# Moving a 4-column copy from ScalarE to GpSimd in a four-layer vision network, and rewriting the order of all steps

## The chip, the cores and the metric

One Trainium2 chip, all 8 cores. Each core runs the same program on its own eighth of the images; nothing is exchanged. The time is that of the slowest core, in device microseconds. Five engines of a core take part: TensorE (PE, with its weight loads as PEld), VectorE (DVE), ScalarE (ACT), GpSimd (POOL) and SyncE (SP, which here only issues DMAs). Each runs its own instruction stream in order; they meet at semaphores.

## The reference

64 images of 3 x 224 x 224. Everything is f32 except the last block's quantized weights and activations.

```python
h = patches(x) @ W.T                                  # 196 tokens of 192 per image
h = h + fastweight(ln(h))     # 8 heads of 64, decay 0.95; writes come from image 0 alone
h = h + gelu(ln(h) @ Win.T + b) @ Wout                # hidden 768
h = h + mamba(ln(h))          # I=384 channels, N=16 states, conv of 4
#   dt = softplus(...);  state = exp(A*dt)*state + dt*B*u;  y = sum_n state*C
#   y = (y + u*D) * silu(gate);  out = y @ out_proj
h = h + bitlinear(silu(gate)*up)                      # int8 activations, ternary weights, 512
```

The mamba state runs along the 196 tokens of each image, for 384 x 16 channel-state pairs. This recurrence is the largest part of the work.

## The kernel before

A core has 8 images in two groups of four (g). A group's tokens are laid out as 7 tiles of 112 (28 tokens of each of 4 images), taken in pairs p = 0..3: tiles 0-1, 2-3, 4-5 and 6.

*Setup* builds, from image 0, the matrices of the fast-weight layer: x0tok, x0 statistics, x0tr, then k0, v0 and the gates, the products a and b, transposes trab 0..13 (each turned into rows by ScalarE's arow and VectorE's brow), and the running sums m 0..5. *Quant* takes the mean absolute value of the last block's weights (qsum 0 and qsum 1 on ScalarE) and rounds them. *Front* (g, p) does for one pair: the load of its patches (xload), the embedding (tok, one step per tile), layer norm, fast-weight layer (sc, mask, ao, asum, h1), the hidden layer (hid, gelu, fo, h2), and the third norm and transpose (tr3, turn3).

*Mixer, rows, gate, scan* are the mamba layer. There are four passes s, a first half (even s, tiles 0-3, 112 tokens per image, so 448 columns) and a second half (odd s, tiles 4-6, 84 tokens, 336 columns) for each group. A pass has 48 units, 3 channel blocks by 16 states. A unit is: exp (ScalarE, into one of 3 PSUM banks), dbu (VectorE, input times B into one of 5 state buffers), scan (VectorE), cmul (GpSimd, state times C), ssum (TensorE, accumulates over the 16 states in PSUM). dbu of unit i waits for ssum of unit i - 5, which frees its buffer. In a first-half pass, ext copies the last column of each of the unit's four images (128 x 4) out of the state buffer ahead of cmul, which multiplies in place; in the second-half pass ins puts it back in as the scan's start. *Back* (g, p) is the out projection and the quantized block up to the store.

The order of the work is written out by hand: the table AT (line 161 on) holds for each of 42 streams the place of each of its steps among all 2135, and schedule() sorts them. Each engine's block walks that one list and issues its own steps, so a step's place decides what stands ahead of it in its engine's queue. Waits on semaphores are in the step itself (done(...)). PSUM banks are handed out by Plan, which follows the same list. SyncE walks it too, and the loads of weights are tied to steps of it:

```python
elif name == "xload":                                  # SyncE, line 437
    if p >= 2: sp.wait_ge(*done("tok", g, p - 2))      # buffer free: last tile's tok of that pair
    sp.dma_start(xst[...], xt[g, :, a:b])
    if (g, p) == (0, 1): load(begun[1], ...)           # fast-weight layer's six weights
    elif (g, p) == (0, 3):
        load(begun[3], ...); load(rates_loaded, ...)   # mixer's weights
        load(begun[4], [qraw, qraw2, identb, gin, gout, wop])   # last block's
```

The first qsum waits for all of begun[4] (line 777), k0 for all of begun[1], and so does VectorE's wgr (line 934), the copy of the gate weights. ScalarE's queue issues the loads of mask, decp, wfi and wfo at the very start.

Of the kernel before, what the change touches and what calls it, by code (L numbers as in the profile page):

```python
# [5 lines left out]
ALU = mybir.AluOpType  # L6
ACT = mybir.ActivationFunctionType
# [38 lines left out]
UNITS = IC * N  # L46
# [101 lines left out]
def streams():  # L148
# [13 lines left out]
    setup=[0, 1, 16, 25, 26, 27, 30, 33, 39, 43, 37, 44, 50, 53, 55, 58, 49, 64, 56, 60, 54, 57, 61, 52, 67, 59, 63, 68, 71, 62, 66, 70, 73, 65, 69, 78, 81, 72, 75, 80, 83, 74, 77, 82, 85, 76, 79, 84, 87, 90, 93, 86, 89, 92, 95, 88, 91, 96, 98, 99, 100, 103, 105, 108, 113, 102, 107, 109, 106, 110, 111, 117, 120, 112, 115, 116, 114, 118, 123, 128, 132, 119, 122, 126, 121, 125, 127, 133, 137, 124, 129, 130, 131, 134, 135, 141, 145, 136, 139, 140, 138, 142, 143, 144, 147, 180, 184, 203, 214, 217, 218],  # L162
    quant=[161, 166, 169, 185, 163, 172, 174, 176, 177, 178, 181, 187, 189, 194, 197, 201],
    front00=[2, 9, 10, 14, 15, 17, 20, 28, 31, 35, 40, 97, 101, 148, 151, 152, 153, 155, 157, 159, 167, 175, 182, 186, 191, 190, 195, 193, 200, 204, 206, 208, 210, 213, 222, 223, 225, 234, 238],
    back00=[1254, 1258, 1266, 1272, 1291, 1298, 1311, 1318, 1342, 1374, 1379, 1390, 1420, 1428, 1444, 1452, 1457, 1465, 1577, 1587, 1599, 1618, 1644, 1662, 1606, 1625, 1636, 1643, 1668, 1682, 1656, 1697, 1707, 1709, 1715, 1722, 1725, 1730, 1735, 1744, 1748],
    front01=[3, 11, 13, 18, 21, 22, 23, 32, 34, 41, 46, 146, 149, 150, 156, 158, 160, 165, 168, 171, 173, 183, 188, 198, 209, 207, 212, 211, 215, 219, 221, 226, 227, 230, 231, 232, 233, 237, 240],
    back01=[1279, 1283, 1294, 1375, 1383, 1387, 1395, 1415, 1398, 1480, 1555, 1560, 1572, 1588, 1639, 1673, 1677, 1683, 1701, 1714, 1726, 1733, 1738, 1754, 1752, 1761, 1772, 1781, 1840, 1848, 1786, 1852, 1861, 1863, 1892, 1898, 1918, 1927, 1934, 1976, 1984],
    front02=[12, 24, 29, 38, 42, 45, 47, 48, 51, 94, 104, 154, 164, 228, 235, 236, 241, 242, 248, 251, 257, 261, 271, 274, 278, 287, 301, 294, 308, 315, 325, 377, 383, 424, 433, 436, 443, 445, 452],
    back02=[1361, 1370, 1391, 1422, 1487, 1492, 1496, 1504, 1501, 1566, 1576, 1597, 1690, 1694, 1719, 1724, 1769, 1773, 1777, 1790, 1798, 1808, 1847, 1862, 1834, 1844, 1853, 1857, 1888, 1973, 1866, 1977, 1985, 1991, 1995, 2001, 2007, 2011, 2014, 2018, 2021],
    front03=[19, 162, 179, 192, 196, 199, 202, 205, 216, 220, 224, 229, 239, 244, 245, 246, 250, 252, 256, 267, 293, 306, 360, 366, 365, 370, 376, 384, 389, 437, 442, 446, 451, 455, 459, 467, 473],  # L170
    back03=[1512, 1573, 1582, 1590, 1593, 1604, 1743, 1619, 1764, 1766, 1774, 1782, 1792, 1796, 1802, 1805, 1830, 1858, 1867, 1887, 1891, 1897, 1981, 1902, 1983, 1989, 1999, 2004, 2008, 2017, 2019, 2023, 2032, 2036],
    front10=[36, 297, 298, 324, 461, 466, 474, 476, 483, 516, 553, 572, 596, 604, 621, 629, 635, 643, 652, 655, 662, 669, 673, 678, 686, 685, 699, 697, 704, 713, 720, 725, 726, 730, 738, 740, 745, 751, 757],
    back10=[1689, 1710, 1747, 1758, 1762, 1765, 1767, 1775, 1779, 1784, 1803, 1814, 1824, 1828, 1835, 1843, 1850, 1855, 1889, 1896, 1904, 1909, 1913, 1990, 1980, 1987, 1998, 2005, 2015, 2024, 2012, 2026, 2037, 2040, 2045, 2049, 2052, 2058, 2063, 2066, 2068],
# [100 lines left out]
def program(nc, xt, x0t, w_tok, w_key, w_query, w_value, w_outt, w_gate, ffn_in, ffn_out,  # L274
# [4 lines left out]
    with ExitStack() as ctx:  # L279
# [459 lines left out]
        def _(act):  # L739
            for dst, src in ((mask[:], mask_c), (decp[:], decp_c), (wfi[:], ffn_in), (wfo[:], ffn_out)):  # L740
                act.dma_start(dst, src).then_inc(begun[2], 16)
            for name, *key in order:
# [114 lines left out]
                elif name == "exp":  # L857
# [7 lines left out]
                    if i % UNITS < RATES:  # L865
                        act.wait_ge(*done("dAzero", s, i % UNITS))
                    else:
                        for w in emptied(name, i):
                            act.wait_ge(*w)
                    act.activation(carried(ps(name, i), s)[:, :, 1:], images(dt[:, c, :], s), ACT.Exp, scale=amat[:, c, n:n + 1]).then_inc(sems[name], 1)  # L870
                elif name == "ext":

                    i, = key
                    s = i // UNITS
                    act.wait_ge(*done("scan", i))
                    act.activation(carry[:, i % UNITS, :], carried(st[:, i % STBUF, :], s)[:, :, LEN[0]], ACT.Copy).then_inc(sems[name], 1)  # L876
                elif name == "ins":
# [482 lines left out]
```

## Time and profile before

| | us |
|---|---|
| three runs, median (lowest to highest) | 582.51 (582.38 to 582.67) |
| the profiled execution | 581.76 |
| its span, slowest core (core 3) | 580.0 |
| spans of the 8 cores | 574.1 to 580.0 |
| VectorE, TensorE, ScalarE, GpSimd busy | 436.4, 444.2, 382.3, 287.0 |

The span runs from the first to the last instruction of a core. A busy time is the union of an engine's instructions; waits on semaphores and the issuing of DMAs are not in it. A row of instructions names the source line, the engine, the operation, the tile written and those read, and the shape. ssm_mem is the memory of the mamba layer (and of setup's inputs, which it overlays), front_mem that of front and back, and bank is PSUM. What ended an idle time (the releaser) is inferred from semaphores.

### The profile page before, as it was taken

The page shows a single profiled execution, that of the slowest core. Times are in us where ns is not written, and L with a number is a line of the kernel's source. Part 1 is how long each engine was busy: PE and PEld are TensorE (multiplying, and loading weights), DVE is VectorE, ACT ScalarE, POOL GpSimd, SP SyncE. Part 2 cuts the span into 40 slices and gives each one's busy share as a digit, 9 for nine tenths or more (in the row PEclk, how much of TensorE's full clock was granted, in tenths as well). Part 3 has the DMA queues.
Part 4 walks back from the last instruction along what each step waited for, and adds up shares of the span by engine and source line. Part 5 has one row for each costly group of instructions (what it writes and reads, how often), then busy time and mean ns, then how long its engine had stood idle before and what let it go on. Part 6 is the DMA issues. An engine that isn't in the chain of part 4 may idle for free. (4 is left out here: it accounts for less than half of the span.)

```text
span 580.0 us, 6876 instructions; the slowest of 8 cores (574.1 to 580.0 us)
## 1 busy us (share of the span) xinstructions
PE 444.2 (77%) x1941; PEld 305.2 (53%) x1941; DVE 436.4 (75%) x855; ACT 382.3 (66%) x767; POOL 287.0 (49%) x447
## 2 busy tenths in 40 slices
PE   0728999999686987988888889869686685767644
PEld 0718899958554634755555466636242352333423
DVE  0020547250799999868989989998999999999775
ACT  0113436269984789859687987776999998674422
POOL 0010002120357466645563747666587857787753
PEclk9978999999897998999989879996889887768755
DMA  8535301007920004420000880000373000000001
GB/s 231 172 91 115 87 1 49 1 0 223 284 77 2 0 29 118 143 96 1 1 1 1 252 260 0 2 1 1 96 190 100 0 1 12 1 0 13 18 12 31
DMA packets 18104, 39.30 MB, mean 68 GB/s; under 512 B 3617, under 2 KB 13505, under 8 KB 17970
## 3 DMA queue, kind: packets, MB, share of 16 engines
q1 hardware_dynamic: 17568, 37.58, 22.8%
q10 hardware_dynamic: 498, 1.29, 0.7%
q8 instruction: 16, 0.26, 0.2%
q14 instruction: 22, 0.18, 0.1%
HBM read 37.45 MB, written 1.40 MB: 67 GB/s over the span
## 5 line engine op out<-in xcount | busy, mean ns | idle before, releaser
L1247 POOL TENSOR_TENSOR ssm_mem<-ssm_mem 128x448 f32<-128x448 f32 (+1 forms) x192 | 181.6, 960 | 134.6 <-ACT ssm_mem L876 87.5
L686 PE MATMUL bank<-ssm_mem,ident 128*128 128x448 f32 (+1 forms) x384 | 169.3, 563 | 36.6 <-POOL ssm_mem L1247 27.3
L1110 DVE TENSOR_TENSOR_SCAN ssm_mem<-bank,ssm_mem 128x452 f32<-128x452 f32 (+1 forms) x192 | 179.9, 965 | 5.7 <-ACT bank L870 3.6
L686 PEld LDWEIGHTS bank<-ssm_mem,ident 128*128 128x128 f32 x384 | 73.2, 211 | 104.7 <-POOL ssm_mem L1247 65.1
L870 ACT ACTIVATE bank<-ssm_mem,amat 128x448 f32<-128x448 f32 (+1 forms) x192 | 109.6, 582 | 17.8 <-DVE ssm_mem L1110 16.1
L1098 DVE TENSOR_TENSOR ssm_mem<-bank,ssm_mem 128x448 f32<-128x448 f32 (+1 forms) x192 | 100.6, 548 | 9.3 <-PE bank L686 8.9
L583 PE MATMUL bank<-wtok,front_mem 128*112 128x192 f32 x168 | 34.1, 368 | 32.7 <-DMA front_mem<-in_xt 31.3
L870 ACT ACT_TABLE_LOAD x40 | 51.3, 1283 | 0.7
L583 PEld LDWEIGHTS bank<-wtok,front_mem 128*112 128x112 f32 x168 | 31.9, 204 | 33.6 <-issue 20.4
L1004 DVE BATCH_NORM_STATS2 stats<-h 112x6 f32<-112x192 f32 x42 | 13.1, 348 | 43.5 <-ACT h L786 35.4
L659 PE MATMUL bank<-xT,winp 96*128 96x448 f32 (+1 forms) x96 | 38.5, 537 | 8.1 <-ACT ssm_mem L823 3.4
L803 ACT ACTIVATE xln<-h,small 112x192 f32<-112x192 f32 x42 | 20.9, 537 | 30.1 <-POOL small L1211 30.0
L630 PE MATMUL bank<-xT,wfi 96*128 96x224 f32 (+1 forms) x192 | 37.4, 344 | 2.7 <-ACT front_mem L812 1.8
L1210 POOL TENSOR_TENSOR small<-small,nhalf 112x2 f32<-112x2 f32 (+1 forms) x24 | 16.5, 687 | 46.1 <-DVE small L1021 46.1
L630 PEld LDWEIGHTS bank<-xT,wfi 96*128 96x128 f32 x192 | 34.0, 196 | 7.5 <-issue 4.1
L640 PE MATMUL bank<-wfo,front_mem 128*112 128x192 f32 x168 | 31.0, 341 | 8.4 <-ACT front_mem L812 8.3
L876 ACT ACTIVATE ssm_mem<-ssm_mem 128x4 f32<-128x4 f32 x96 | 18.0, 199 | 27.1 <-DVE ssm_mem L1110 26.7
L640 PEld LDWEIGHTS bank<-wfo,front_mem 128*112 128x112 f32 x168 | 28.6, 185 | 11.7 <-ACT front_mem L812 11.0
L659 PEld LDWEIGHTS bank<-xT,winp 96*128 96x128 f32 x96 | 18.8, 204 | 24.2 <-issue 14.1
L1225 POOL TENSOR_TENSOR h<-h,xln 112x384 f32<-112x384 f32 (+1 forms) x8 | 7.2, 896 | 37.5 <-DVE xln L1047 37.4
L1061 DVE SCALAR_TENSOR_TENSOR ssm_mem<-bank,cw,ssm_mem 128x336 f32<-128x336 f32 (+3 forms) x36 | 22.1, 618 | 3.9 <-ACT ssm_mem L823 3.1
L714 PE MATMUL bank<-qwi,front_mem 96*112 96x512 bf16 x56 | 20.7, 507 | 4.4 <-ACT front_mem L888 2.3
(155 smaller groups left out, 723.5 us busy)
## 6 DMA issues: line engine op xcount, KB each, us to landing
ssm_mem<-rows_scratch SPq DMA_DIRECT2D x16, 896.0 KB, 12.9
ssm_mem<-rows_scratch SPq DMA_DIRECT2D x16, 672.0 KB, 4.9
front_mem<-in_xt SPq DMA_DIRECT2D x6, 672.0 KB, 18.2
out_tiles<-h SPq DMA_DIRECT2D x6, 168.0 KB, 2.1
ssm_mem<-in_q_in SPq DMA_DIRECT2D x1, 768.0 KB, 5.9
front_mem<-in_xt SPq DMA_DIRECT2D x2, 336.0 KB, 18.7
ssm_mem<-in_x0t SPq DMA_DIRECT2D x1, 588.0 KB, 4.8
wfi<-in_ffn_in ACTq DMA_DIRECT2D x1, 582.0 KB
```

The lines of the kernel that those rows point to most:

```text
L583: mm = pe.matmul(ps(name, g, p)[0:TT, (j - a) * D:(j - a + 1) * D], xst[:, 2 * (p % 2) + j - a, k, :], wtok[:, k, :], start=k == 0, stop=k ...
L630: mm = pe.matmul(ps(name, g, p, k)[:, m * w:(m + 1) * w], wfi[0:kk, e, hc * 128:(hc + 1) * 128], xT[0:kk, e, a * TT:b * TT], start=e == 0, ...
L640: mm = pe.matmul(ps(name, g, p)[0:TT, (j - a) * D:(j - a + 1) * D], gT[:, hc, (j - a) * TT:(j - a + 1) * TT], wfo[:, hc, :], start=hc == 0 ...
L659: mm = pe.matmul(to, winp[:, e, cc * 128:(cc + 1) * 128], tile_columns(e, a, b), start=e == 0, stop=e == 1)
L686: pe.matmul(images(bank[:, YBANK, :], s), ident[:], carried(st[:, i % STBUF, :], s)[:, :, 1:], start=n == 0, stop=n == N - 1).then_inc(sem ...
L714: mm = pe.matmul(ps(name, g, j, half)[0:TT, :], qT[:, e, j * TT:(j + 1) * TT], qwi[:, e, half * FH:(half + 1) * FH], start=e == 0, stop=e ...
L803: ins = act.activation(to[:, j, :], h[:, g, j, :], ACT.Identity, scale=one(RSTD, j, of), bias=one(SHIFT, j, of))
L870: act.activation(carried(ps(name, i), s)[:, :, 1:], images(dt[:, c, :], s), ACT.Exp, scale=amat[:, c, n:n + 1]).then_inc(sems[name], 1)
L1061: dve.scalar_tensor_tensor(to, past, cw[:, c, m:m + 1], to, ALU.mult, ALU.add).then_inc(sems[name] if m == HALO - 1 else conv_step, 1)
L1098: dve.tensor_tensor(carried(st[:, i % STBUF, :], s)[:, :, 1:], images(bank[:, UBANK, :], s), images(bc[:, 0, n, :], s), ALU.mult).then_inc ...
L1110: dve.tensor_tensor_scan(st[:, i % STBUF, 0:n], bank[:, i % RATES, 0:n], st[:, i % STBUF, 0:n], 0.0, ALU.mult, ALU.add).then_inc(sems[name ...
L1247: pool.tensor_tensor(part, part, images(bc[:, 1, n, :], s), ALU.mult).then_inc(sems[name], 1)
```

## The change

The step ext leaves ScalarE's block and enters GpSimd's, as a tensor_scalar with factor 1.0. In the third pass it also waits for the second pass's ins of the same place in the carry buffer, which both share. The table AT is new in all 42 streams: every engine's steps stand in another order. What each step computes is unchanged.

```diff
-                elif name == "ext":
-                    i, = key
-                    s = i // UNITS
-                    act.wait_ge(*done("scan", i))
-                    act.activation(carry[:, i % UNITS, :], carried(st[:, i % STBUF, :], s)[:, :, LEN[0]], ACT.Copy).then_inc(sems[name], 1)
...
+                elif name == "ext":
+                    i, = key
+                    s = i // UNITS
+                    pool.wait_ge(*done("scan", i))
+                    if s:
+                        pool.wait_ge(*done("ins", i - UNITS))
+                    pool.tensor_scalar(carry[:, i % UNITS, :], carried(st[:, i % STBUF, :], s)[:, :, LEN[0]], 1.0, None, ALU.mult).then_inc(sems[name], 1)
```

From the new AT (place in the whole list, old and new; lower is earlier):

| step | engine | old | new |
|---|---|---|---|
| tok 0 1 2, tok 0 1 3 | TensorE | 11, 13 | 47, 75 |
| x0tok | TensorE | 16 | 7 |
| k0 0 | TensorE | 44 | 28 |
| tok 0 2 4, tok 0 2 5 | TensorE | 24, 29 | 159, 169 |
| xload 0 3 | SyncE | 19 | 127 |
| b 7, a 7 | TensorE | 88, 92 | 73, 60 |
| trab 0, trab 4, m 0 | TensorE | 96, 112, 108 | 78, 83, 93 |
| qsum 0, qsum 1 | ScalarE | 163, 172 | 77, 84 |
| arow 0, arow 1 | ScalarE | 98, 103 | 82, 87 |
| dtp 0 2 | TensorE | 280 | 283 |
| tok 1 0 0, hid 0 2 1 | TensorE | 297, 287 | 234, 275 |
| h2, stats3, minus3 of pair 0 2 | VectorE | 377, 383, 433 | 308, 310, 312 |
| the first scan (scan 0) | VectorE | 323 | 332 |
| the last scan (scan 191) | VectorE | 1970 | 1914 |

In both orders SyncE has nothing between xload 0 2 and xload 0 3, and xload 0 2 waits for tok 0 0 1. Behind scan 191, VectorE has 19 more steps in the new order: peak4, rcp4 (two), round4 (two steps, three instructions), qx (two), y2 (six), peak5 (three), rcp5, round5 and q2. No step that stood behind it stands ahead of it now.

## Rows read from the trace of the kernel before

**Rows 1.** The page, busy time, share of the span and instructions of each engine.
```profile
PE 444.2 (77%) x1941; PEld 305.2 (53%) x1941; DVE 436.4 (75%) x855; ACT 382.3 (66%) x767; POOL 287.0 (49%) x447
```

**Rows 2.** Windows between milestones: stretch, length, busy per engine (instructions), clock, DMA.
```profile
71.40:134.40 63.00, 62.16 (x390) 53.56 (x391) 30.64 (x85) 30.01 (x59) 9.65 (x18) 1.00 0.04 13
134.40:153.00 18.60, 14.15 (x77) 13.08 (x76) 5.33 (x13) 18.22 (x22) 0.00 (x0) 0.95 1.00 268
528.90:580.00 51.10, 28.27 (x137) 18.63 (x136) 35.84 (x86) 16.27 (x32) 31.46 (x81) 0.61 0.07 21
153.00:580.00 427.00, 328.70 (x1222) 201.44 (x1220) 385.84 (x708) 318.83 (x650) 273.38 (x411) 0.86 0.18 55
```

**Rows 3.** Timeline of the opening, VectorE and TensorE: start, duration, instruction.
```profile
40.87 0.69 DVE L935 COPY ssm_mem<-ssm_mem 96x1024 f32<-96x1024 f32 x1 [5.06 <-DMA ssm_mem<-in_w_outt]
44.65 6.21 PE L583 MATMUL bank<-wtok,front_mem 128*112 128x192 f32 x24 [12.60 <-DMA front_mem<-in_xt]
52.35 8.20 PE L525 MATMUL bank<-ssm_mem 96*128 96x196 f32 x48 [0.38 <-ACT ssm_mem L745]
...
65.74 1.49 PE L535 MATMUL bank<-ssm_mem 64*96 64x196 f32 x12
```

**Rows 4.** Timeline of SyncE's DMA issues, opening.
```profile
24.28 4.23 SPq L447 DMA_DIRECT2D front_mem<-in_xt  x2
...
30.86 13.79 SPq L435 DMA_DIRECT2D wdt<-in_w_dt  x1
44.69 3.27 SPq L435 DMA_DIRECT2D wdt<-in_b_dt  x3
...
53.98 0.43 SPq L435 DMA_DIRECT2D wop<-in_w_op  x1
```

**Rows 5.** DMA issues of wop: count, size, median us from issue to landing.
```profile
wop<-in_w_op SPq DMA_DIRECT2D x1, 288.0 KB, 7.6
```

**Rows 6.** Windows of four microseconds in the opening.
```profile
36.00:40.00 4.00, 0.00 (x0) 0.00 (x0) 0.00 (x0) 0.86 (x2) 0.00 (x0) 0.50 0.06 26
44.00:48.00 4.00, 3.35 (x11) 3.22 (x12) 0.00 (x0) 0.00 (x0) 0.00 (x0) 0.50 0.14 42
```

**Rows 7.** Timeline of TensorE behind dtp 0 2: a hid step, four embedding steps.
```profile
135.17 1.79 PE L630 MATMUL bank<-xT,wfi 96*128 96x224 f32 x8
...
138.52 7.96 PE L583 MATMUL bank<-wtok,front_mem 128*112 128x192 f32 x48
```

**Rows 8.** Timeline of ScalarE: arow 0, qsum 0, qsum 1.
```profile
68.58 0.33 ACT L766 ACTIVATE ssm_mem<-bank 112x192 f32<-112x192 f32 x1 [0.76 <-PE bank L546]
...
79.91 1.90 ACT L778 ACTIVATE ssm_mem<-ssm_mem 96x2048 f32<-96x2048 f32 x1
...
91.96 0.83 ACT L781 ACTIVATE ssm_mem<-ssm_mem 128x768 f32<-128x768 f32 x1
```

**Rows 9.** Groups by line and form: busy, mean ns, idle before and its releasers.
```profile
L1247 POOL TENSOR_TENSOR ssm_mem<-ssm_mem 128x448 f32<-128x448 f32 x96 | 101.0, 1067 | 94.1 <-ACT ssm_mem L876 87.5 <-issue 3.1 <-DVE ssm_mem L1110 2.9
L1110 DVE TENSOR_TENSOR_SCAN ssm_mem<-bank,ssm_mem 128x452 f32<-128x452 f32 x96 | 101.0, 1081 | 1.0 <-ACT bank L870 1.0
...
L870 ACT ACT_TABLE_LOAD x40 | 51.3, 1283 | 0.7
...
L1098 DVE TENSOR_TENSOR ssm_mem<-bank,ssm_mem 128x448 f32<-128x448 f32 x96 | 56.3, 608 | 7.8 <-PE bank L686 7.4
...
L876 ACT ACTIVATE ssm_mem<-ssm_mem 128x4 f32<-128x4 f32 x96 | 18.0, 199 | 27.1 <-DVE ssm_mem L1110 26.7
...
L1158 DVE SCALAR_TENSOR_TENSOR front_mem<-bank,small_b,front_mem 112x512 f32<-112x512 f32 x14 | 10.4, 742 | 4.6 <-ACT front_mem L897 4.6
...
L1230 POOL TENSOR_SCALAR ssm_mem<-ssm_mem,cvec 128x4 f32<-128x4 f32 x6 | 1.9, 310 | 4.4 <-DVE ssm_mem L1069 4.4
```

**Rows 10.** Two lines of VectorE: instructions, durations in ns as min/median/max.
```profile
L1110 DVE TENSOR_TENSOR_SCAN ssm_mem<-bank,ssm_mem x192: 831/965/1099, 153.0 to 528.0; 128x452 f32<-128x452 f32 x96, 128x340 f32<-128x340 f32 x96
...
L1148 DVE TENSOR_SCALAR front_mem<-front_mem,small_b x14: 302/713/2646, 413.3 to 560.7; 112x192 f32<-112x192 f32 x14
```

More of the change, by code:

```diff
@@ new lines @@
+    quant=[167, 170, 206, 215, 77, 84, 143, 146, 147, 148, 149, 152, 155, 158, 161, 165],
+    front00=[8, 14, 15, 16, 17, 20, 21, 22, 23, 24, 25, 86, 95, 150, 154, 156, 157, 160, 162, 164, 168, 174, 179, 189, 196, 195, 198, 197, 201, 204, 205, 207, 210, 213, 216, 218, 219, 223, 232],
+    back00=[1285, 1290, 1296, 1298, 1303, 1306, 1311, 1316, 1389, 1355, 1402, 1406, 1442, 1458, 1467, 1477, 1486, 1532, 1568, 1574, 1586, 1604, 1613, 1690, 1589, 1618, 1632, 1648, 1661, 1699, 1658, 1704, 1718, 1723, 1727, 1737, 1740, 1745, 1763, 1838, 1850],
@@ new lines @@
+    front01=[26, 47, 75, 90, 92, 97, 99, 108, 110, 129, 132, 145, 151, 153, 163, 166, 171, 172, 173, 177, 181, 185, 191, 200, 208, 202, 209, 203, 212, 217, 220, 224, 226, 227, 228, 229, 233, 236, 238],
+    back01=[1299, 1304, 1310, 1312, 1318, 1349, 1380, 1390, 1394, 1453, 1461, 1464, 1478, 1480, 1481, 1671, 1685, 1688, 1917, 1922, 1931, 1935, 1939, 1950, 1925, 1929, 1933, 1937, 1944, 1953, 1952, 1960, 1965, 1967, 1970, 1972, 1975, 1978, 1982, 1984, 1988],
+    front02=[29, 159, 169, 175, 180, 182, 183, 184, 188, 211, 221, 225, 231, 237, 240, 241, 244, 253, 254, 256, 260, 263, 266, 267, 273, 275, 279, 284, 296, 301, 302, 308, 310, 311, 312, 313, 314, 331, 430],
@@ new lines @@
+    front13=[323, 944, 974, 984, 987, 1003, 1009, 1021, 1047, 1064, 1086, 1132, 1142, 1160, 1171, 1174, 1177, 1183, 1185, 1191, 1218, 1228, 1232, 1243, 1246, 1256, 1248, 1264, 1272, 1280, 1283, 1288, 1292, 1297, 1302, 1333, 1339],
+    back13=[1964, 2035, 2040, 2044, 2048, 2051, 2056, 2055, 2059, 2065, 2069, 2074, 2077, 2083, 2090, 2094, 2096, 2097, 2103, 2107, 2109, 2115, 2118, 2113, 2121, 2123, 2124, 2126, 2127, 2129, 2130, 2132, 2133, 2134],
+    mixer0=[239, 243, 245, 249, 242, 247, 248, 255, 246, 252, 257, 262, 271, 276, 277, 278, 281, 282, 294, 280, 292, 300, 305, 283, 299, 306, 315],
@@ new lines @@
+    rows0=[285, 286, 287, 288, 289, 291, 293, 295],
+    gate0=[250, 258, 251, 261, 259, 264],
+    scan00=[319, 316, 2, 320, 321, 332, 337, 339, 343, 318, 3, 325, 322, 335, 342, 345, 352, 317, 4, 327, 324, 341, 349, 353, 359, 5, 336, 326, 344, 350, 358, 363, 6, 346, 328, 362, 366, 367, 372, 354, 348, 364, 370, 374, 379, 356, 357, 368, 377, 380, 383, 365, 373, 376, 382, 385, 392, 369, 375, 381, 389, 404, 410, 378, 386, 391, 394, 409, 418, 384, 388, 393, 398, 415, 423, 387, 397, 400, 421, 425, 433, 395, 403, 408, 424, 431, 438, 402, 417, 420, 442, 448, 456, 405, 426, 432, 446, 454, 465, 412, 429, 437, 452, 463, 470, 474, 479],
@@ new lines @@
+    mixer1=[458, 466, 469, 490, 472, 482, 514, 522, 489, 494, 524, 529, 548, 559, 563, 564, 571, 574, 686, 699, 577, 588, 590, 695, 702, 836, 846, 860, 904, 910],
+    rows1=[587, 622, 632, 646, 653, 684, 698, 724],
+    gate1=[528, 539, 854, 886, 890, 978],
+    scan10=[708, 685, 692, 704, 714, 728, 731, 751, 696, 738, 712, 719, 741, 746, 755, 718, 739, 726, 732, 745, 750, 780, 740, 742, 735, 748, 759, 781, 743, 747, 736, 753, 765, 784, 756, 752, 757, 763, 768, 786, 764, 758, 766, 772, 774, 805, 788, 762, 782, 791, 795, 809, 789, 767, 785, 793, 798, 812, 794, 779, 787, 797, 804, 816, 802, 796, 800, 803, 807, 822, 810, 801, 811, 815, 821, 830, 813, 819, 820, 825, 834, 841, 817, 824, 823, 833, 839, 844, 827, 829, 837, 842, 848, 862, 831, 835, 840, 847, 856, 863, 874, 1315, 1372],
```

68 lines of the change are left out of this document (26 added, 42 removed).

## The prediction

> **What bounds the kernel now.** I read the page first: VectorE is busy 436.4 of 580.0 us, more than ScalarE or GpSimd, and TensorE's 444.2 is high too [rows 1]. An average over stages says little, so the next view was the windows, cut at milestones: the first product that builds the attention map (step m 0) starts at 71.4, the last projection of the first mixer (dtp 0 2) at 134.4, the first scan at 153.0, and the last scan ends at 528.9 [rows 2]. From 71.4 to 134.4 TensorE is busy 62.16 of 63.00 us: the opening is bound by TensorE. From 153 on it is VectorE: 385.84 busy of 427.00, so 41.2 idle, of which 15.3 lie in the 51.1 us after the last scan and 25.9 before it. So the time is the first scan's start, plus VectorE's queued work, plus its idle time, and each part of the change is priced by which of these three it moves.
>
> Third, the timeline of the opening, because the diff writes a new order there. TensorE takes the third pair's embedding at 44.65, as soon as its patches are there, and k0 0 only at 52.35. VectorE's copy of the gate weights (wgr, which waits for all attention weights) runs at 40.87, so k0 could have run then [rows 3]. SyncE's timeline shows the loads that hang on an order: the load of the fourth pair (end of the 4.23 us entry, issued about 28.1) and behind it, in the same queue, all mixer and FFN weights to wop at 53.98 [rows 4]. The issue table gives the landing: 7.6 us after issue for wop [rows 5].
>
> **The change, part by part.** *The new place of two steps in the opening.* xload 0 3 waits until the embedding of the second pair's last tile (tok 0 1 3) is done. In the old order that is TensorE's fourth step, in the new one it stands behind the attention products, just ahead of trab 0. At the same time ScalarE's qsum 0 moves from behind arow 11 to ahead of arow 0, and qsum 0 waits for the whole last group of weights, which SyncE issues behind xload 0 3. So in the new kernel:
> - k0 0 can start when the attention weights are there, at 40.9 [rows 3]. TensorE's clock is then down: the windows show 0.50 (1.2 GHz) granted at 36 to 40 with TensorE idle, and still 0.50 at 44 to 48 although it works [rows 6]; two embedding steps took 6.21 there [rows 3], four took 7.96 at full clock [rows 7], so the cold start cost 6.21 - 3.98 = 2.2. I charge 2 us for the cold start.
> - From k0 0 to the end of the b products took 52.35 to 67.23, 14.9 us [rows 3]. The new order has the same steps with tok 0 1 2 and tok 0 1 3 among them, 2 x 1.99 [rows 7]. So tok 0 1 3 ends at 40.9 + 2 + 14.9 + 4.0 = 61.8, where it ended at 28.1 before.
> - From there SyncE issues. From the fourth pair's load (28.1) to wdt (30.86) is 2.8; wdt's own 13.79 was a held-up queue, otherwise an issue takes about 0.5; from b_dt (44.69) to wop (53.98) is 9.3 [rows 4]. That is 12.6, and 7.6 for wop to land [rows 5]: 82.0. In the old kernel wop was there at 61.6 and qsum 0 at 79.91 did not wait.
> - qsum 0 takes 1.90, arow 0 0.33 [rows 8], qsum 1 0.83 and arow 1 0.33 [rows 8]; with two accumulator reads and the handovers to VectorE's brow 1 I make it 4.0: m 0, which waits for arow 1, starts at 86.0 instead of 71.4. TensorE has only five trab steps and sc 0 0 (about 3 us) to do between 61.8 and 86.
>
> *TensorE's work from m 0 to dtp 0 2.* In the old order 62.2 busy [rows 2]. Comparing the two orders, the new one puts these between m 0 and dtp 0 2 that stood before m 0 or behind dtp 0 2: three embedding steps (3 x 1.99), hid 0 2 1 (1.79) [rows 7], and two transpose steps (0.6 each, my estimate: four small transposes in a third of a hid step's time), and takes trab 4 (0.3, estimate in the same way) out. That is 62.2 + 6.0 + 1.8 + 1.2 - 0.3 = 70.9, plus 0.8 idle as before and 2 for a second cold start after some 20 us of waiting. dtp 0 2 starts at 86.0 + 70.9 + 0.8 + 2 = 159.7, not 134.4. From dtp 0 2 to the first scan it was 18.6, a chain through ScalarE (18.2 busy) and the rows' load; the new order has as much TensorE work in it and puts h2 and norm3 of the third pair ahead, so I keep 18.6. **First scan at 178.3, 25.3 us later.**
>
> *The copy (ext), moved to GpSimd.* ScalarE loses 96 activations of 18.0 us and the 26.7 it waited ahead of them; GpSimd's multiply sat idle 87.5 us until ScalarE's copy came [rows 9]. GpSimd gets 96 tensor_scalar of 128x4. The nearest row is the one of that shape with a column as scalar, 1.9 us for six, 310 ns; other small ones run at some 0.2, so 19 to 30 us, in stretches where GpSimd is a bit over half busy (the multiply takes 1067 ns where VectorE's scan alone takes 1081, and dbu comes on top) [rows 9]. It fits beside VectorE, and the chain scan, copy, multiply, sum loses one handover. On the path it is worth nothing directly, since VectorE seldom waited for that chain; its price, if the cover were gone, is bounded by the same 30 us. In the passes with the copy, VectorE waited 7.4 us ahead of dbu for ssum to free a state buffer [rows 9]: I take 2 us of that back.
>
> Here a rule bears. The scan's duration is 831 to 1099 ns over both widths while GpSimd is active half of the time; round4's tensor_scalar, all operands in SBUF, runs from 302 to 2646 [rows 10]. The Trainium skill (SBUF — State Buffer, Who interferes with whom) says that a VectorE instruction with two SBUF inputs or in a 2-port mode is fully blocked by a GpSimd instruction that reads SBUF, and one with at most one SBUF input is not. By that rule the 96 copies leave dbu and scan alone (each has one operand in PSUM), and the trace agrees. A blanket reading (every copy blocks VectorE once) would add up to 30 us; I take none.
>
> *The order after the first scan.* Counting function changes in ScalarE's two orders gives 96 table loads before and 88 after; at 1283 ns [rows 9] that is 10.3 us off ScalarE, in an engine that the scans rarely wait for (1.0 us in the first-half passes [rows 9]). Between the last scan and the end the new order leaves VectorE more: 19 steps stand behind scan 191 that stood ahead of it (six y2 at 742 ns [rows 9], three peak5, three round4 instructions at a median of 713 [rows 10], one round5 pair, one q2 and small ones), 13 to 15 us. The work is the same in sum, and the tail, which held 35.84 busy in 51.1, gets filler for its gaps: from 15.3 idle I take 8. The body's 25.9 go to 22 with the copy and the tables. **Idle 30 instead of 41.2**; bounds: 22 (half of the body's idle and tail's idle gone) and 41 (nothing given back).
>
> VectorE's work behind the first scan: 385.84 less h2, stats3, aggr3 and minus3 of the third pair, which now stand ahead, about 2.2: 383.6.
>
> *The sum.* 178.3 + 383.6 + 30 = 591.9 span. The profiled execution took 581.76 with a span of 580.0, so 1.8 lie around it, and the median of the runs shown, 582.51, lies 0.75 above it: 594.5 us.
>
> *What the skill says of the wait for the attention weights.* The DMA share is 0.06 at 36 to 40, when the weights are still on their way [rows 6]: one sixteenth, one engine at work. DMA: Bandwidth & Descriptors (the Trainium skill, Why a DMA increments its semaphore by 16 and not by 1) says that the engines used are the largest number up to 16 that divides the slowest dimension; wfi has 97 rows, so it goes to one engine. The trace agrees. By that rule nothing in the change could bring k0 ahead of 40.9.
>
> **Rivals.**
> 1. *The weights are there when qsum 0 asks* (faster). Place: ScalarE's queue ahead of arow 0. For it: the loads themselves need 13 us of issue and were done 7.6 after the last. If ScalarE did not wait, m 0 would start about 66 without a second cold start, and the same sum gives 572.5. The point from which it decides: m 0 at 74 gives 582.5, so the weights would have to land by 70, eight after tok 0 1 3, less than the issuing alone takes. Against it: the wait of xload 0 3 is in the code. 4 in 100.
> 2. *The stall is there, but the new order gives it back.* Idle behind the first scan down to 18 or less of 41.2: 582 or below. For it: ScalarE had 27 us of waiting for the scan and 10 us of table loads that go. Against it: only 7.4 us of VectorE's idle time was for ssum in the passes that the copy is in, and the last chain, one pair's steps in turn through four engines, leaves gaps that nothing fills. 7 in 100.
> 3. *The stall is there and the rest gets worse.* The copies delay the multiply on GpSimd, or ScalarE's loads bunch where VectorE needs exp (from scan 47 to scan 72 the new order has 13 table loads and the old 6, 16.7 us of loads against 7.7 in a stretch of some 45). Place: VectorE waiting for exp or dbu in the body. With 12 us more idle than before, 53, the sum gives 617.5; it passes my range at idle 42. 9 in 100.
>
> **How the numbers follow.** My case has 80 in 100. Its terms: landing 4 us sooner to 2 later, cold starts 0 to 4, idle 22 to 41: 583 to 606. The rest lies outside, 11 below and 9 above, so this is also the range of 8 in 10. What a measurement here can tell is about 0.2%, 1.2 us. Faster than 581.3: rival 1 and most of rival 2, 0.09. Within: 0.03, the rest of rival 2 and the edge of my case. Slower: 0.88.
>
> **What would show it.** In the new profile: the first DMA issue of winp at about 62 instead of 28.5; ScalarE idle until qsum 0 at about 82 with a DMA named as releaser; TensorE idle some 18 us ahead of the transposes' products at 86, its clock at 0.5 there; first scan near 178; table loads 88; the copies on GpSimd at 0.2 to 0.3 us; VectorE idle behind the first scan near 30. The forecast is wrong if qsum 0 runs before 70, or if the first scan starts before 165, or if VectorE's idle time behind it leaves 20 to 42.

## The result and the profile after

The changed kernel takes 602.61 us (median of 4 runs, 600.97 to 603.99) where the kernel before takes 582.44: ratio 1.0349, interval 1.0320 to 1.0378. It is slower by 20.2 us. The profiled execution has its slowest core (core 7) at a span of 602.1 us. In some executions the cores of one die show a lower granted clock and the time is some per cent longer; such executions are left out of every time given here, and the traces of e7 and e8, which are of such executions, are read at a core that was not slowed.

The same cuts as in [rows 2] come first, in windows of the changed kernel (stretch, length, busy per engine with instructions, clock, DMA share, GB/s). The first runs from m 0 to dtp 0 2, the second to the first scan, the third to the end of the last scan, the fourth is the rest, the fifth the last two together.

```profile
86.90:159.70 72.80, 71.30 (x438) 62.27 (x439) 33.07 (x98) 30.43 (x63) 12.89 (x22) 0.98 0.07 20
159.70:178.30 18.60, 12.71 (x73) 11.46 (x71) 6.85 (x20) 18.39 (x25) 0.89 (x2) 0.93 0.83 241
178.30:536.50 358.20, 293.23 (x1027) 180.54 (x1028) 332.13 (x595) 272.62 (x491) 248.04 (x401) 0.88 0.20 64
536.50:602.10 65.60, 37.19 (x179) 23.72 (x177) 46.90 (x108) 26.31 (x53) 44.88 (x105) 0.61 0.06 17
178.30:602.10 423.80, 330.42 (x1204) 204.26 (x1204) 379.03 (x701) 298.93 (x544) 292.92 (x505) 0.84 0.18 57
```

And the one of the kernel before that [rows 2] lacks, from its first scan to the end of its last:

```profile
153.00:528.90 375.90, 300.43 (x1086) 182.81 (x1084) 349.99 (x623) 302.55 (x618) 241.91 (x331) 0.90 0.20 60
```

The first scan starts at 178.3 instead of 153.0: 25.3 us. From the first scan to the end of the last it is 358.2 against 375.9, and VectorE's idle time in that stretch has not moved, 26.1 against 25.9 (358.20 - 332.13, 375.90 - 349.99). It is shorter because VectorE is busy 17.9 us less in it. Behind the last scan it is 65.6 against 51.1: VectorE busy 46.90 of it, idle 18.7 against 15.3, and GpSimd busy 44.88 against 31.46. The three changes, +25.3, -17.7 and +14.5, are the 22.1 us by which the two spans differ.

The opening is in three views. SyncE's DMA issues (start, duration, what), which answer to [rows 4]; ScalarE's timeline with the first qsum and arow 0, which answers to [rows 8]; and the wait ahead of it:

```profile
23.64 39.29 SPq L447 DMA_DIRECT2D front_mem<-in_xt  x2
62.98 0.43 SPq L435 DMA_DIRECT2D winp<-in_w_inp  x1
...
75.49 0.78 SPq L435 DMA_DIRECT2D wop<-in_w_op  x1
```

```profile
83.13 1.91 ACT L778 ACTIVATE ssm_mem<-ssm_mem 96x2048 f32<-96x2048 f32 x1 [24.29 <-DMA wop<-in_w_op]
...
85.03 0.31 ACT L766 ACTIVATE ssm_mem<-bank 112x192 f32<-112x192 f32 x1
```

```profile
ACT ssm_mem L778 <- DMA wop<-in_w_op: 24.3, 1, 24.3
```

winp leaves at 62.98 instead of 28.55 (the 39.29 us entry is one load issued and the next one held back until tok 0 1 3 was done), wop at 75.49 instead of 53.98. It lands 7.6 us later, as before [rows 5], and qsum 0 runs at 83.13 after 24.3 us in which ScalarE waited for that very load. arow 0, whose data had been there since 62.7, comes behind it at 85.03 instead of 68.58. TensorE shows what it costs, with tok 0 1 3 and the first two m steps in its timeline, and then the windows of 4 us that follow:

```profile
60.37 2.20 PE L583 MATMUL bank<-wtok,front_mem 128*112 128x192 f32 x12
...
86.92 2.85 PE L555 MATMUL bank<-front_mem,ssm_mem 112*96 112x192 f32 x8 [21.10 <-DVE front_mem L951]
...
90.56 1.47 PE L555 MATMUL bank<-front_mem,ssm_mem 112*96 112x192 f32 x8
```

```profile
84.00:88.00 4.00, 1.08 (x4) 1.00 (x5) 1.94 (x6) 3.41 (x10) 0.00 (x0) 0.50 0.01 2
88.00:92.00 4.00, 4.00 (x24) 3.72 (x23) 2.19 (x10) 1.53 (x4) 0.88 (x2) 0.72 0.00 0
```

The clock granted to TensorE is 0.50 at 84 to 88, after 21 us without work, and 0.72 on average in the four after; m 0 took 2.85 us, the second m step, the same eight matmuls 3.6 us later, 1.47. The last view is the groups by line and form that answer to [rows 9]:

```profile
L1249 POOL TENSOR_TENSOR ssm_mem<-ssm_mem 128x448 f32<-128x448 f32 x96 | 101.1, 1061 | 7.4 <-POOL ssm_mem L1238 0.4
...
L1104 DVE TENSOR_TENSOR_SCAN ssm_mem<-bank,ssm_mem 128x452 f32<-128x452 f32 x96 | 101.1, 1083 | 1.3 <-ACT bank L870 0.7
...
L1092 DVE TENSOR_TENSOR ssm_mem<-bank,ssm_mem 128x448 f32<-128x448 f32 x96 | 56.2, 610 | 11.1 <-PE bank L686 10.8
...
L870 ACT ACT_TABLE_LOAD x36 | 46.2, 1283 | 0.6
...
L1238 POOL TENSOR_SCALAR ssm_mem<-ssm_mem 128x4 f32<-128x4 f32 x96 | 22.6, 237 | 42.6 <-DVE ssm_mem L1104 42.1
```

GpSimd's multiply waits 7.4 us in the first-half passes instead of 94.1. The copy takes 237 ns there, and now the copy waits for the scan, 42.6 us. VectorE's dbu stands idle 11.1 us, 10.8 of it for ssum, not less than the 7.8 before.

### The profile page after: what moved, and what is told of

Read it like the earlier page. It is cut to its first block and busy times, and to the rows that moved or that the text cites. A ratio compares the mean times of both kernels' runs of the same rounds, so it can differ in the third digit from the quotient of the medians.

```text
span 602.1 us, 6918 instructions; the slowest of 8 cores (595.5 to 602.1 us)
## 1 busy us (share of the span) xinstructions
PE 453.0 (75%) x1941; PEld 313.5 (52%) x1941; DVE 430.9 (72%) x855; ACT 362.5 (60%) x663; POOL 309.0 (51%) x543
## 5 line engine op out<-in xcount | busy, mean ns | idle before, releaser
L686 PE MATMUL bank<-ssm_mem,ident 128*128 128x448 f32 (+1 forms) x384 | 171.6, 568 | 42.2 <-POOL ssm_mem L1249 31.4
L1238 POOL TENSOR_SCALAR ssm_mem<-ssm_mem 128x4 f32<-128x4 f32 x96 | 22.6, 237 | 42.6 <-DVE ssm_mem L1104 42.1
L630 PE MATMUL bank<-xT,wfi 96*128 96x224 f32 (+1 forms) x192 | 39.2, 362 | 1.2 <-ACT front_mem L812 1.0
L630 PEld LDWEIGHTS bank<-xT,wfi 96*128 96x128 f32 x192 | 36.4, 213 | 7.0 <-issue 4.2
L583 PE MATMUL bank<-wtok,front_mem 128*112 128x192 f32 x168 | 31.5, 342 | 1.9 <-issue 1.9
L640 PE MATMUL bank<-wfo,front_mem 128*112 128x192 f32 x168 | 29.0, 327 | 3.3 <-ACT front_mem L812 3.3
L583 PEld LDWEIGHTS bank<-wtok,front_mem 128*112 128x112 f32 x168 | 28.7, 186 | 3.3 <-issue 3.1
L640 PEld LDWEIGHTS bank<-wfo,front_mem 128*112 128x112 f32 x168 | 27.1, 177 | 6.0 <-ACT front_mem L812 4.5
L555 PE MATMUL bank<-front_mem,ssm_mem 112*96 112x192 f32 x48 | 9.8, 361 | 21.1 <-DVE front_mem L951 21.1
L497 PE MATMUL bank<-ident,xln 112*96 112x112 f32 x84 | 13.3, 282 | 14.9 <-ACT xln L803 6.3
L1055 DVE SCALAR_TENSOR_TENSOR ssm_mem<-bank,cw,ssm_mem 128x336 f32<-128x336 f32 (+3 forms) x36 | 22.1, 618 | 1.2 <-ACT ssm_mem L823 0.3
```

The source lines that it names most:

```text
L583: mm = pe.matmul(ps(name, g, p)[0:TT, (j - a) * D:(j - a + 1) * D], xst[:, 2 * (p % 2) + j - a, k, :], wtok[:, k, :], start=k == 0, stop=k ...
L630: mm = pe.matmul(ps(name, g, p, k)[:, m * w:(m + 1) * w], wfi[0:kk, e, hc * 128:(hc + 1) * 128], xT[0:kk, e, a * TT:b * TT], start=e == 0, ...
L640: mm = pe.matmul(ps(name, g, p)[0:TT, (j - a) * D:(j - a + 1) * D], gT[:, hc, (j - a) * TT:(j - a + 1) * TT], wfo[:, hc, :], start=hc == 0 ...
L686: pe.matmul(images(bank[:, YBANK, :], s), ident[:], carried(st[:, i % STBUF, :], s)[:, :, 1:], start=n == 0, stop=n == N - 1).then_inc(sem ...
L1055: dve.scalar_tensor_tensor(to, past, cw[:, c, m:m + 1], to, ALU.mult, ALU.add).then_inc(sems[name] if m == HALO - 1 else conv_step, 1)
L1238: pool.tensor_scalar(carry[:, i % UNITS, :], carried(st[:, i % STBUF, :], s)[:, :, LEN[0]], 1.0, None, ALU.mult).then_inc(sems[name], 1)
```

## The experiments

Each ratio is to the kernel before on the same chip; the 602.61 us of the changed kernel are those of the section above. Stretches are read from each one's trace, at its slowest core where no other is named. A helper in the spliced orders takes the head of one order and the rest of the other (X, Y and CUT stand for what each experiment puts there):

```python
first, then = arrange(X), arrange(Y)
head = first[:first.index(CUT)]
return head + [step for step in then if step not in set(head)]
```

**The opening alone** (e2_new_opening).

```diff
+ X = NEW, Y = OLD, CUT = ("scan", 0); the copy stays on ScalarE
```

> The kernel before with the new order up to the first scan and the old order for all that is left; the copy stays on ScalarE. Theory: first scan at 178, then the old 427 us less what the new opening did ahead: span 605, time 606, ratio 1.040. Rival (the opening's 25 us are partly given back behind the first scan, since VectorE finds more ready): 590 to 598.

Measured: 606.26 us, ratio 1.0417 (1.0384 to 1.0451). First scan at 178.5, last at 555.5, 377.0 us from the one to the other where the kernel before takes 375.1. The late start alone costs 24.5 us, and nothing behind it gives any back: the rival falls.

**The old opening with the new rest** (e1_old_opening).

```diff
+ X = OLD, Y = NEW, CUT = ("scan", 0); the copy on GpSimd
```

> The changed kernel with the old order up to the first scan and the new order for all that is left; the copy on GpSimd. Theory (the loss is the late start; what follows costs the same as in the changed kernel): first scan at 153 as before, 424 us from there to the end, span 577, time 579, ratio to the kernel before 0.994. Rival (the rest of the new order only ran that well because the late start gave it ready data and finished fronts): first scan at 153 but more than 430 us behind it, time 586 or more. Rival (the new rest is itself the loss): 590 or more.

Measured: 584.9 us, ratio 1.0052 (1.0031 to 1.0072). Between the theory and the rival: the first scan is at 158.6, not 153. VectorE's timeline at the seam:

```profile
156.89 0.56 DVE L1087 TENSOR_TENSOR h<-bank,h 112x384 f32<-112x384 f32 x1 [3.59 <-PE bank L692]
...
158.57 3.07 DVE L1156 TENSOR_TENSOR_SCAN ssm_mem<-bank,ssm_mem 128x452 f32<-128x452 f32 x3
```

The scan stands behind h2 of the third pair, which the new order had placed ahead of the first scan; here it waits 3.6 us for TensorE's fo. That is a cost of my seam. From the first scan on it is 425.6 us against 423.8 in the changed kernel, so the stretch behind the scan does not depend on the late start. With 5.6 us of seam taken off, an old opening with the new rest would be at some 579.3, no worse than the kernel before (my subtraction, not a run).

**The copy alone** (e3_copy_only).

```diff
+ order = arrange(OLD); the copy on GpSimd
```

> The old order throughout, only the copy moved from ScalarE to GpSimd. Theory (the copy is off the path that sets the end): GpSimd gains 22 us of busy time, its wait for ScalarE's copy (87 us before) goes, VectorE's idle behind the first scan stays within 3 us of 41; time 580 to 584, ratio 0.996 to 1.003. Rival (it costs: the multiply comes later on GpSimd, ssum frees the state buffers later): 590 or more. Rival (it pays): 576 or less, because dbu no longer waits for ssum.

Measured: 578.18 us, ratio 0.9941 (0.9923 to 0.9960): 3.6 us less. The groups by line and form of this kernel (L1142 is dbu, L1288 the copy):

```profile
L1142 DVE TENSOR_TENSOR ssm_mem<-bank,ssm_mem 128x448 f32<-128x448 f32 x96 | 56.5, 611 | 9.5 <-PE bank L736 9.1
...
L1288 POOL TENSOR_SCALAR ssm_mem<-ssm_mem 128x4 f32<-128x4 f32 x96 | 22.0, 231 | 65.0 <-DVE ssm_mem L1154 64.2
```

The copy costs GpSimd 22.0 us and the time falls all the same, so the first rival falls. The second is wrong as well in its reason: dbu's wait for ssum is 9.5 us, more than the 7.8 of [rows 9]. The gain is less than it named and slightly more than the theory's. In the trace the stretch from the first to the end of the last scan is as before (mean of the eight cores 373.9 us against 374.4), and what differs is the end. Behind the last scan a core of either kernel takes one of two times: 51.1 to 51.3 us on six cores of the kernel before and 48.5 or 48.6 on two, against 51.3 on one core here, the slowest, and 48.4 to 48.6 on seven. What makes the two times is read under e10. That the copy's move brings this about, and not chance in the two executions, is not shown.

**The copy back on ScalarE, new order** (e9_copy_back).

```diff
- pool.tensor_scalar(carry[...], ..., 1.0, None, ALU.mult)
+ act.activation(carry[...], ..., ACT.Copy)      # at the places of the new order
```

> The changed kernel with the copy back on ScalarE, at the places that the new order gives it. Theory (moving the copy to GpSimd gains some 3.5 us in any order, as it did alone): 605 to 608, ratio 1.039 to 1.044, like the kernel with the new opening alone. Rival (the new order is laid out for the copy on GpSimd, and ScalarE's queue holds it up): 612 or more. Rival (the copy's place is indifferent in this order): 601 to 604.

Measured: 605.68 us, ratio 1.0397 (1.0379 to 1.0416), 3.1 us above the changed kernel, whose interval ends at 1.0378. The copy's move is worth about the same in both orders, and the new order does not hang on it. It is not worth it in the same place: here the end is the same (65.5 to 65.8 us behind the last scan on every core of both), and the stretch from the first to the end of the last scan grows from 357.1 to 359.9 us, mean of the eight cores. This kernel and that of e2 have the new opening and ScalarE's copy in common and differ in the order behind the first scan alone; 605.68 and 606.26 us, with intervals that overlap, say that the new order there neither gives nor costs.

**The two embedding steps early** (e4_toks_early).

```diff
+ moved = [("tok", 0, 1, 2), ("tok", 0, 1, 3)]   # new order, directly behind ("tok", 0, 0, 1)
```

> The changed kernel with two steps moved: the embedding of the second pair's two tiles stands directly behind that of the first pair, so that the fourth pair's load and all weights behind it are issued at about 26 us instead of 60. Theory (ScalarE's wait for the last weight ahead of arow 0 is the loss): the weights land near 62 to 64, arow 0 runs at 64 to 66, m 0 at 66 to 68, first scan at 156 to 160, time 580 to 585, ratio 0.996 to 1.005. Rival (the setup's new order is bound by TensorE or by something else in it, and ScalarE's wait covers it): first scan at 170 or later, time 595 or more.

Measured: 583.4 us, ratio 1.0036 (1.0016 to 1.0057). Two steps moved take 19 of the 20 us back (18 by the ratios), and the first scan comes 19.0 us sooner. ScalarE's timeline (L832 is qsum 0, L820 arow):

```profile
63.18 1.91 ACT L832 ACTIVATE ssm_mem<-ssm_mem 96x2048 f32<-96x2048 f32 x1 [5.43 <-DMA wop<-in_w_op]
...
65.09 0.31 ACT L820 ACTIVATE ssm_mem<-bank 112x192 f32<-112x192 f32 x1
```

qsum 0 still waits, 5.4 us, and arow 0 runs at 65.09 instead of 85.03. m 0 is at 67.0, dtp 0 2 at 140.7, the first scan at 159.3. The 6.3 us that it stays behind the kernel before are the rest of the opening's order: the embedding and hid steps that it puts ahead of dtp 0 2.

**The sums late, the loads late** (e8_qsum_late).

```diff
+ moved = [("qsum", 0), ("qsum", 1), ("qtot",), ("qmean",), ("qfloor",), ("qinv",)] + ...   # and qw, directly behind ("fo", 0, 0, 1)
```

> The changed kernel with the sums and the rounding of the last block's weights (qsum, qtot, qmean to qw) moved behind the first fo step, and the embedding of the second pair left late, so that the weights still land near 83 us. Theory (what cost was ScalarE's queue held by qsum 0 ahead of arow 0): arow 0 at 63, m 0 at 65 to 67, first scan at 157 to 161, time 581 to 586. Rival (the late loads cost by themselves, since something else needs them: the mixer's weights, the fourth pair, the rates): first scan at 165 or later, time 590 or more.

Measured: 586.96 us, a single run, so without an interval, and 1 us above the theory's range. ScalarE at core 0, and TensorE's window from m 0 to dtp 0 2:

```profile
60.98 0.99 ACT L820 ACTIVATE ssm_mem<-bank 112x192 f32<-112x192 f32 x3 [4.12 <-PE bank L600]
...
93.24 1.90 ACT L832 ACTIVATE ssm_mem<-ssm_mem 96x2048 f32<-96x2048 f32 x1
```

```profile
63.70:140.50 76.80, 70.98 (x440) 62.73 (x439) 33.28 (x95) 33.04 (x64) 11.24 (x22) 0.96 0.23 52
```

tok 0 1 3 ends near 61 and wop leaves at 73.2, nearly as late as in the changed kernel (75.5), yet arow 0 runs at 60.98, m 0 at 63.7 and the first scan at 159.2. The rival falls: the late loads by themselves did not hold the first scan. What cost was the queue: one step that waits, ahead of one that could run. The 76.8 us to dtp 0 2 hold 5.8 idle, more than the 1.5 of the changed kernel: 5.4 of them are one wait of TensorE, at 103.0, for h2 on VectorE, which stands behind the rounding of the weights (102.3 to 107.9) that this edit put there.

**GpSimd's share of the end** (e5_gain_narrow) and **VectorE's share of the end** (e6_dve_narrow), both the changed kernel with work left out:

```diff
- pool.tensor_tensor(y2[:, j, :], y2[:, j, :], gout[:], ALU.mult)
+ pool.tensor_tensor(y2[:, j, 0:64], y2[:, j, 0:64], gout[:, 0:64], ALU.mult)        # e5
...
- dve.tensor_reduce(one(PEAK2, j, small_b), y2[:, j, :], ...)
+ dve.tensor_reduce(one(PEAK2, j, small_b), y2[:, j, 0:64], ...)                     # e6, round5 likewise
```

> The changed kernel with gain5 on GpSimd over 64 of its 512 columns (the gain of the last block's hidden features is left out for the others). Twelve of its 14 instructions lie behind the last scan, 15.5 us of GpSimd's 44.9 there; they shrink to some 0.3 us each, so GpSimd has 12 us less to do. Theory (behind the last scan the new order is bound by GpSimd): the stretch behind the last scan shrinks by 7 to 11 us from 65.6, time 592 to 596. Rival (that stretch is bound by VectorE's 46.9 us or by the chain of one pair): it shrinks by 0 to 3 us, time 599 to 603.

> The changed kernel with peak5 and round5 on VectorE over 64 of their 512 columns (the rest of the maximum and of the rounding is left out). Behind the last scan VectorE has some 10 us less of its 46.9. Theory (GpSimd binds there): the stretch behind the last scan shrinks by 1 to 5 us, of which half lies in the last pair's own chain, time 598 to 602. Rival (VectorE binds there): it shrinks by 7 to 10 us, time 592 to 596.

Measured: 592.49 us for the first (ratio 1.0219, 1.0179 to 1.0260), 599.34 for the second (1.0321, 1.0298 to 1.0345). Their windows behind the last scan, the first one's and then the second one's:

```profile
532.40:589.70 57.30, 34.82 (x179) 23.18 (x177) 41.07 (x107) 25.98 (x53) 33.90 (x105) 0.66 0.07 19
```

```profile
533.80:596.90 63.10, 36.35 (x179) 23.37 (x177) 38.49 (x107) 26.20 (x53) 44.16 (x105) 0.65 0.06 17
```

With 11.0 us less of GpSimd (33.90 against 44.88) the stretch falls from 65.6 to 57.3. With 8.4 less of VectorE (38.49 against 46.90) it falls to 63.1. Per microsecond of its engine the first cut is worth 0.76, the second 0.30. The first is not clean: with GpSimd's multiplies narrow VectorE's busy time falls too, from 46.90 to 41.07, with the same instructions (the last section shows how). At 0.30 per us that accounts for some 1.7 of the 8.3 us (my estimate), and the rest is GpSimd's. The chain followed back from the last instruction agrees: behind the last scan it holds 29.6 us of GpSimd's instructions and 7.9 right behind them in the changed kernel, and 6.3 and 1.7 with the first cut. GpSimd binds there.

**The same in the old order** (e10_old_gain_narrow).

```diff
- pool.tensor_tensor(y2[:, j, :], y2[:, j, :], gout[:], ALU.mult)
+ pool.tensor_tensor(y2[:, j, 0:64], y2[:, j, 0:64], gout[:, 0:64], ALU.mult)        # in the kernel before
```

> The kernel before with gain5 on GpSimd over 64 of 512 columns (the gain of the others is left out), the same cut that took 10 us off the changed kernel. Six of the 14 instructions lie behind its last scan, 7.9 us. Theory (only the new order's longer tail is bound by GpSimd; the rest of the old kernel is bound by VectorE): 578 to 581, 1 to 3 us less, of which the last pair's own two or three gain5 steps are most. Rival (GpSimd binds the old tail as well): 573 to 576.

Measured: 575.58 us, ratio 0.9884 (0.9867 to 0.9902). Its window behind the last scan:

```profile
526.50:573.30 46.80, 28.40 (x137) 18.73 (x136) 31.49 (x86) 16.27 (x32) 25.78 (x81) 0.63 0.08 23
```

The expectation missed: 6.5 us less, not 1 to 3. The stretch falls from 51.1 to 46.8 with 5.7 us less of GpSimd, 0.75 per microsecond, the same number as in the new order but not the same cause. VectorE's busy time there falls as well, from 35.84 to 31.49 with the same 86 instructions, and the trace shows where. The lines are VectorE's round4 (L1148) and GpSimd's gain5 (L1283) in the kernel before, on core 3 and then on core 0:

```profile
552.15 2.50 POOL L1283 TENSOR_TENSOR front_mem<-front_mem,gout 112x512 f32<-112x512 f32 x2
552.22 2.54 DVE L1148 TENSOR_SCALAR front_mem<-front_mem,small_b 112x192 f32<-112x192 f32 x2
```

```profile
549.25 0.54 DVE L1148 TENSOR_SCALAR front_mem<-front_mem,small_b 112x192 f32<-112x192 f32 x2
549.83 1.47 POOL L1283 TENSOR_TENSOR front_mem<-front_mem,gout 112x512 f32<-112x512 f32 x1
```

Where gain5 starts 0.07 us ahead of round4, the two round4 instructions take 1303 and 1315 ns; on cores 0 and 2, where round4 comes first, they take 308 to 314. They lie on the chain that ends last (L1148 has 2.47 us of it at 552.30), and this is what makes the two times behind the last scan, 51.1 to 51.3 and 48.5 to 48.6. With the narrow gain5 they take 357 and 370 ns, and every core has 46.8 or 46.9. So of the 4.3 us at core 3, 1.9 are two VectorE instructions set free, and against cores 0 and 2 the cut is worth 1.7 us, 0.3 per microsecond of GpSimd. The old chain behind the last scan holds 13.2 us of GpSimd, 13.2 of VectorE and 11.8 of TensorE: GpSimd is one of several there, and that it binds the old end is not shown. The new order has 13.4 us more of GpSimd behind the last scan (44.88 against 31.46); at 0.76 per us that would be 10 of the 14.5 us by which that stretch grew (my estimate).

**Old until scan 96, then new** (e7_splice_96).

```diff
+ X = OLD, Y = NEW, CUT = ("scan", 96); the copy on GpSimd
```

> The old order up to scan 96 (start of the third pass) and the new order from there, the copy on GpSimd. From the traces: scan 95 starts at 328.7 in the old order with the copy moved, and from scan 95 to the end the new order took 242.5 to 243.2 in all three traces that have it, the old 245 to 248. Theory (the stretches add): end at 571 to 573, time 573 to 575, ratio 0.985 to 0.989. Rival (the new order's second half ran well because its own first half had left other work done): a stall at the splice as in the kernel with the old opening, 5.6 us there, time 578 to 582.

Measured: 576.8 us, ratio 0.9925 (0.9899 to 0.9951). It is faster than both kernels, 2 us short of the theory. The window behind its last scan, at core 5, is that of the changed kernel again:

```profile
507.10:572.80 65.70, 37.24 (x179) 23.75 (x177) 46.96 (x108) 26.30 (x53) 44.95 (x105) 0.61 0.06 17
```

The seam itself is clean (scan 95 at 327.4, scan 120 at 378.7). Against the copy alone (0.9941, other runs of the kernel before) the intervals overlap: the new order's second half is not shown to be better than the old.

**The gain split between GpSimd and VectorE** (e11_gain_split, e12_gain_split_old), complete kernels:

```diff
+ elif name == "gain5v":                     # tiles with odd j, VectorE
+     dve.tensor_tensor(y2[:, j, :], y2[:, j, :], gout[:], ALU.mult).then_inc(sems[name], 1)
```

> The spliced order (old up to scan 96, new from there, copy on GpSimd; 577 us, 575.5 at its best) with gain5 of the odd tiles on VectorE instead of GpSimd; the result is complete. In the 64 us behind the last scan GpSimd gives up five or six instructions of 1.3 us and VectorE takes as many of 0.6 to 0.7. Theory (GpSimd binds there): 3 to 6 us less, 571 to 574, ratio 0.981 to 0.987. Rival (VectorE becomes the bound at once): 576 to 579.

> The same split of gain5 in the old order with the copy on GpSimd (578.2 us). Theory (the old tail isn't bound by GpSimd, and VectorE, which is the bound ahead of the last scan, gets 4 us more there): 577 to 581. Rival (it helps as it does in the spliced order): 573 to 575.

Measured: 576.31 us on the spliced order (ratio 0.9896, 0.9882 to 0.9911) and 576.90 on the old order with the copy moved (0.9903, 0.9886 to 0.9920). The first missed. On core 5 of each, the stretch behind the last scan falls only from 65.7 to 64.1 us with 6.4 us less of GpSimd (38.51 against 44.95) and 0.9 more of VectorE (47.84 against 46.96), and from the start of scan 95 to that of the last scan it grows from 178.9 to 181.3: one of the six moved steps lies there, at 454.4, and takes 2.47 us, where the same step takes 0.68 or 0.69 in four of its other five places. The second came out 0.1 below its theory's range. Both are complete and some 4.3% ahead of the changed kernel and 1% ahead of the one before; they are not told apart from each other, nor from the 576.8 of e7.

## Why the prediction came out, and where it did not

The time, 602.6, lies 8.1 above the 594.5 forecast and inside 583 to 606. Which way it moves, and by what mechanism in the opening, came out; the idle time behind the first scan did not. It is 14.8 us above the 30 forecast, past the 41 that was its upper bound and outside the 20 to 42 by which the forecast said it would show itself wrong. That the time stayed in the range is in part luck: VectorE's work came out 4.6 lower than charged, and the median lies 1.4 below the profiled execution, where the forecast put it 0.75 above. The range does not follow from its terms either: all at their low ends (4 sooner, no cold start, 8 less idle) they give 578.5, at their high ends (2 later, 11 more idle) 607.5. By its own steps:

- *k0 0 at 40.9, tok 0 1 3 done at 61.8, weights landed at 82.0, m 0 at 86.0.* Measured: 39.1, 62.6, 83.1, 86.9. Two errors cancel in the second: k0 0 started 1.8 sooner than the earliest time that the forecast gave it, and the stretch from there to the end of tok 0 1 3 took 23.4 us, not 20.9. The two-position argument (a load hangs on a step that moved back, a step that waits for it moved forward in an in-order queue) is confirmed by both ways of undoing it, e4 and e8.
- *TensorE's work from m 0 to dtp 0 2, 70.9, and a cold start of 2.* Measured 71.30 busy in 72.8, the cold start included in the busy time; dtp 0 2 at 159.7 as forecast, since m 0 was 0.9 later and the stretch 0.9 shorter.
- *18.6 to the first scan, at 178.3.* Measured 18.6 and 178.3.
- *The copy is free on GpSimd, 19 to 30 us busy.* Measured 22.6, and moving it gains 3.6 us alone and 3.1 in the new order. The 2 us that I took for dbu's wait did not come from there: that wait rose to 11.1, from 7.8 in [rows 9].
- *VectorE's work behind the first scan 383.6.* Measured 379.03, 4.6 less. Below.
- *Idle 30 instead of 41.2.* This step failed: 44.8 (423.8 - 379.0). The term of the body, 25.9 to 22, was mis-sized: 26.1 (26.1 to 26.4 on six of the eight cores, 22 on two). ScalarE shed 8 table loads (96 to 88, 40 to 36 of them ahead of exp) and the copies, and no scan came sooner for it, as its own row said it would not. The term of the tail, 15.3 to 8, had the sign wrong: 18.7. I counted the 19 steps that VectorE gets behind the last scan and took them as filler for its gaps; I did not count what GpSimd gets with them. GpSimd's own work there went from 31.5 to 44.9, and its part is chains of small instructions. The chain of waits of the changed kernel shows it; of the 53 us from 532 to 585, GpSimd's instructions are 32.6 and the time right behind them 7.9:

```profile
545.99 1.27 POOL front_mem L1285
547.25 0.17 POOL small_b L1271
547.42 0.08 issue
547.50 0.23 POOL small_b L1272
547.73 0.10 issue
547.83 0.27 POOL small_b L1274
548.10 1.26 POOL front_mem L1285
549.37 0.15 POOL small_b L1280
```

The columns are start, duration and what; "issue" is the engine waiting for nothing that the profile shows. Between the small instructions stand 0.08 and 0.10 us here, and the 1.3 us gain steps (L1285) lie among them. e5 and e6 settle that this engine is the bound there, and my count by VectorE's work and idle time alone holds only ahead of the last scan.

Of the rivals, the first fell with the 24.3 us that ScalarE waited. The second (the order gives the stall back) is what e2 and e9 exclude: the same opening and the same engine for the copy, and they come out alike. The third had the sign of the idle time, by 3.6 us and not 12, and not its place: it grew behind the last scan, not in the body.

## What to carry to other kernels

In a program whose engines follow one written order, read a reordering first for steps that wait on a transfer: find what issues that transfer, what gates the issue, and what now stands behind the waiting step in its engine's queue. Two steps moved out of 2135 were 19 of 20 us. A stall in an opening that one engine fills was paid in full here. When work is moved behind the last milestone, count it on every engine there, and follow the chain rather than the busy times: in the changed kernel VectorE is busy 46.9 us of that stretch and GpSimd 44.9, and it is GpSimd that sets it.

## What the runs showed of the hardware

VectorE's busy time fell by 5.5 us in all (436.4 to 430.9) with the same instructions. Two lines of each kernel, after and then before, GpSimd's gain step and VectorE's round4:

```profile
L1285 POOL TENSOR_TENSOR front_mem<-front_mem,gout 112x512 f32<-112x512 f32 x14 | 18.1, 1296 | 0.5 <-ACT front_mem L895 0.5
...
L1142 DVE TENSOR_SCALAR front_mem<-front_mem,small_b 112x192 f32<-112x192 f32 x14 | 6.9, 527 | 3.5 <-POOL small_b L1281 3.5
```

```profile
L1283 POOL TENSOR_TENSOR front_mem<-front_mem,gout 112x512 f32<-112x512 f32 x14 | 18.2, 1303 | 4.6 <-ACT front_mem L901 4.5
...
L1148 DVE TENSOR_SCALAR front_mem<-front_mem,small_b 112x192 f32<-112x192 f32 x14 | 11.9, 884 | 0.6 <-POOL small_b L1279 0.6
```

round4 takes 527 ns on average in the changed kernel and 884 in the one before, with the same operands, the fastest near 305 in both. gain4 (112x384 with both operands in SBUF) went from 882 to 607. Of the 14 round4 instructions of [rows 10], seven take 302 to 319 ns and seven 1107 to 2646. Each of those seven lies beside a large multiply of GpSimd (L1247 or L1283) that was running when it started, and ends 0.12 us behind the end of one; the one of 2646 lies over four. Beside GpSimd's instructions on 112x2 no delay shows (302 and 311 ns at 542.2). The Trainium skill (SBUF — State Buffer, Who interferes with whom) says that a VectorE instruction with two SBUF inputs, or one in a 2-port mode, which tensor_scalar can enter, contends with a GpSimd instruction that reads SBUF, and that the one issued later is blocked until the other ends. The durations beside the large multiplies agree, and so do the two orders of issue shown under e10; those beside the 112x2 instructions do not show it. scan and dbu, with one operand in PSUM, kept theirs: 1083 and 610 against 1081 and 608, with 96 GpSimd instructions more beside them. So the busy time of an engine is itself a thing that an order changes, by a per cent here, and where such a pair meets on the last chain, as under e10, which of the two comes first decides over 2.6 us of the time.
